# Attention's seventeen rounds written out, and the residual addition moved to the head of VectorE's step

## The diff under test

The helper that lays out the rounds no longer opens a hardware loop, so all 17 rounds are emitted one after the other on each of the five engines, with a constant round number in each. In VectorE's step, the residual addition, which falls in steps 3 and 7 of each window, is emitted ahead of the division by the softmax sum and the masking of the transposed probabilities, where it had come after both.

```diff
-        def bodies(eng, body):
-
-            body(Body(0, 0, 0))
-            body(Body(1, 0, 1))
-            with eng.Fori(2, HM - 1) as m:
-                body(Body(m, 0))
-            body(Body(HM - 1, 0, HM - 1))
-            body(Body(HM, 1, HM))
-            body(Body(HM + 1, 1, HM + 1))
-            with eng.Fori(HM + 2, NM - 1) as m:
-                body(Body(m, 1))
-            body(Body(NM - 1, 1, NM - 1))
-            body(Body(NM, 1, NM))
+        def bodies(body):
+
+            for m in range(NM + 1):
+                body(Body(m, 0 if m < HM else 1, m))
...
             def body(y):
                 for p in range(8):
                     for j in range(2):
+                        if residual_tile(y, p, j) is not None:
+                            residual(y, p, residual_tile(y, p, j))
                         u, jj = (p - 3, 1) if j == 0 else (p - 2, 0)
                         if y.here(u, 0):
                             divide(y, u, jj)
                         if y.here(p, 3):
                             mask_transposed(y, p, j)
-                        if residual_tile(y, p, j) is not None:
-                            residual(y, p, residual_tile(y, p, j))
```

More of the change, by code:

```diff
@@ L444, in body @@
                             sp.dma_start(xb[:], rows(x, r + 1)).then_inc(xb_landed, 16)
-            bodies(sp, body)
+            bodies(body)
             sp.wait_ge(x1t_evac, 2 * B)
@@ L600, in body @@
                             out_projection(y, p, s)
-            bodies(pe, body)
+            bodies(body)
             for t in range(NT):
@@ L694, in body @@
                             split_high(i, n)
-            bodies(act, body)
+            bodies(body)
             for t in range(NT):
@@ L769, in body @@
                         pool.tensor_tensor(tap0[:, 0:1], tap0[:, 0:1], tap0[:, 1:2], ALU.add).then_inc(tap_added, 1)
-            bodies(pool, body)
+            bodies(body)
             power(ve2, rs2, ve2_ready, rs2_ready, B)
@@ L962, in body @@
                             split_low(i, n)
-            bodies(dve, body)
+            bodies(body)
             ln2_stats(2 * B - 1, 1)
```

## The computation

```python
x = x + attn(layernorm(x))            # qkv projection, rope, 32 query and 8 key heads of 64, window 128, sinks
x = x + xattn(ctx, ctx, layernorm(x)) # causal long convolution of the outer products k_i * v_j, times q
x = x + layernorm(x) @ sum_r(factors[r]) / sqrt(8) + bias

# attn, per head:
logits = where(mask, -inf, q @ k.T * SM_SCALE)
m = max(logits); e = exp(logits - m)
w = e / (sum(e) + exp(sink - m))
out = (w @ v) @ out_w.T + out_b
```

## Baseline

| what | value |
|---|---|
| median of three runs | 2185.22 us (2184.93 to 2189.57) |
| profiled execution, its own time | 2187.89 us |
| its span in the trace | 2185.7 us |
| TensorE (PE) busy | 1988.6 us, 91% |
| VectorE (DVE) busy | 1610.8 us, 74% |
| ScalarE (ACT) busy | 935.4 us, 43% |
| GpSimd (POOL) busy | 771.3 us, 35% |
| idle of PE ahead of L574, ended by L895, whole span | 55.0 us, 48 waits |
| PE instructions in 1000 to 1100 us (round 9, written out, lies in it) | 865, busy 95.28 us |
| PE instructions in 1200 to 1300 us (looped rounds) | 835, busy 92.64 us |
| instructions loaded by the two instruction queues | 1.82 MB and 0.78 MB |

### Its profile

One profiled execution on the slowest core, in us unless ns is written; L12 is line 12 of the kernel. 1 busy time (PEld: TensorE's weight loads), 2 busy tenths in 40 slices (PEclk: granted clock), 3 DMA queues, 4 the chain that ended last, 5 costly groups with the idle time before them and its releaser, 6 DMA issues. The chain is left out here.

```text
span 2185.7 us, 49034 instructions
## 1 busy us (share of the span) xinstructions
PE 1988.6 (91%) x15488; PEld 1619.9 (74%) x15488; DVE 1610.8 (74%) x5784; ACT 935.4 (43%) x3481; POOL 771.3 (35%) x879
## 2 busy tenths in 40 slices
PE   5799999999999989899999999999996899999699
PEld 4688877787877867778778777878774677677587
DVE  4777777776777766667767676767774699999787
ACT  3454545454545444444544454544542222222233
POOL 2244334333333333323322232223330454454354
PEclk8999999999999999999999999999998899999799
DMA  5147111111111121211111111111112633333364
GB/s 184 51 102 150 51 59 48 49 61 56 49 50 49 66 85 56 72 36 68 49 50 49 50 50 56 53 51 49 50 50 66 225 90 86 85 88 88 105 226 157
DMA packets 73966, 170.37 MB, mean 78 GB/s; under 512 B 6928, under 2 KB 15632, under 8 KB 73632
## 3 DMA queue, kind: packets, MB, share of 16 engines
q1 hardware_dynamic: 64160, 146.80, 20.4%
q0 software_dynamic: 3840, 8.39, 2.1%
q10 hardware_dynamic: 5760, 12.59, 1.5%
HBM read 109.03 MB, written 50.41 MB: 73 GB/s over the span
## 5 line engine op out<-in xcount | busy, mean ns | idle before, releaser
L646 ACT ACTIVATE pr<-pr,mx 128x128 f32<-128x128 f32 x1024 | 399.0, 391 | 441.5 <-DVE mx L847 441.5
L717 POOL TENSOR_TENSOR m<-m,rope_sb 128x512 f32<-128x512 f32 x160 | 206.6, 1291 | 563.2 <-ACT m L633 563.2
L514 PE MATMUL wP<-xTh,wh 128*128 128x256 f32 x1280 | 380.5, 297 | 5.8 <-DVE xTl L807 3.5
L514 PE MATMUL wP<-xTl,wh 128*128 128x256 f32 x1280 | 366.1, 286 | 0.0
L514 PE MATMUL wP<-xTh,wl 128*128 128x256 f32 x1280 | 364.7, 285 | 0.0
L1095 PE MATMUL y<-kv,tap 128*128 128x288 f32 x1280 | 330.1, 414 | 27.4 <-DVE res L1143 9.3
L1095 PEld LDWEIGHTS y<-kv,tap 128*128 128x128 f32 x1280 | 240.5, 192 | 116.9 <-issue 24.3
L856 DVE TENSOR_TENSOR den<-ac,es 128x4 f32<-128x4 f32 x256 | 63.1, 246 | 302.0 <-ACT es L649 270.5
L574 PE MATMUL oP<-woh,oTh 128*128 128x512 f32 x512 | 223.3, 436 | 55.0 <-DVE x L895 55.0
L514 PEld LDWEIGHTS wP<-xTh,wh 128*128 128x128 f32 x1280 | 248.7, 194 | 8.5 <-issue 3.1
L514 PEld LDWEIGHTS wP<-xTl,wh 128*128 128x128 f32 x1280 | 248.6, 194 | 0.0
(11 more groups left out here) (108 smaller groups left out, 3781.8 us busy)
## 6 DMA issues: line engine op xcount, KB each, us to landing
tap<-padded_taps SPq DMA_DIRECT2D x64, 256.0 KB, 3.4
kk<-in_ctxt SPq DMA_DIRECT2D x64, 192.0 KB, 3.1
x_in<-in_x SPq DMA_DIRECT2D x16, 512.0 KB, 3.7
xt_split<-xTh SPq DMA_DIRECT2D x16, 512.0 KB, 3.1
xt_split<-xTl SPq DMA_DIRECT2D x16, 512.0 KB, 4.2
xb<-in_x SPq DMA_DIRECT2D x16, 512.0 KB, 4.5
fsum<-in_factors POOLq DMA_DIRECT2D x8, 1024.0 KB, 8.6
x_part_rows<-x SPq DMA_DIRECT2D x16, 512.0 KB, 3.1
```

The source lines that it names most:

```text
L514: last = pe.matmul(wP[:, h * T:(h + 1) * T], w[:, n, c, h * P:(h + 1) * P], a[:, s, c, :], start=(c == 0 and i == 0), stop=(c == KD - 1 an ...
L646: act.activation(pr[:, s, a, cols], pr[:, s, a, cols], ACT.Exp, bias=mx[:, s, i:i + 1], scale=-1.0, accum_out=ac[:, s, i:i + 1])
L717: pool.tensor_tensor(m2[:, s], m2[:, s], rope_sb[:, 1 if i == 0 else 0, 1:3], ALU.mult).then_inc(sin_ready, 1)
```

## On the chip

New time over old: 0.9767, so faster.

| kernel | median us | lowest to highest | runs |
|---|---|---|---|
| before | 2185.07 | 2184.65 to 2189.57 | 4 |
| changed | 2135.27 | 2133.17 to 2135.80 | 4 |

The ratio of the times is 0.9767, with a 95% interval of 0.9753 to 0.9782. The kernel is about 50 us faster. The forecast was 2119 us, 66 us faster, with a range of 2098 to 2143: the range holds the time, and a quarter of the expected gain did not come.

A forecast was written before the change was run, and what follows sets the result against it. The prediction took TensorE to set the pace in attention, so its idle time counts: 2185 - 33 (loop jumps) - 35 (wait for oP) = 2117 us, with 2119 put as likeliest and a range of 2098 to 2143 us.

The forecast's parts named there:

- The jumps: Attention loops: eight jumps back, each 2.97 us of TensorE idle plus about 1.1 us of slower matmuls; 33 us saved.
- No stalls in written-out code: New straight rounds: no gaps expected; opposite case, loading stalls cost 123 us, ending about 2240 us; chance of slower 0.03.
- The wait for oP: Output projection: TensorE waits 55.0 us over the span for the residual addition; placing that first was counted to win 35.
- the 1.8 us: VectorE's step shown: the residual addition, placed first, ends 1.8 us earlier, more than the mean wait of 1.2 us.
- Nothing in between is needed by it: VectorE's step shown: the residual addition needs nothing between the division's start at 504.42 and its own at 506.22 us.
- come 0.6 us later, but TensorE needs them only a step on: VectorE's step: division and mask are delayed 0.6 us by the addition placed first, but TensorE needs them a step later.
- the 37 waits: TensorE between 300 and 1600 us: waits for the residual addition before the next half output projection, 43.7 us in all.
- counted 35: New order: 35 of 55 us won, the rest partly becoming waits for masked scores or normalised rows.

## Review

### Why the prediction was right in sign and in the loops, and too high for the order

**What made the kernel faster.** About two thirds of the 50 us come from the loops' jumps, and the rest from the new place of the residual addition. With the rounds written out alone the kernel took 2151.38 us, 36 us less than the 2187.39 us of the kernel before in the same session; with the new order alone it took 2169.61 us, 18 us less. Both together took 2135.27 us, against 2185.07 us.

**The jumps: right in mechanism and in sum.** The prediction said that TensorE stands still for about 3 us at each of eight jumps back and then runs some 1.1 us late at the slower pace, 33 us in all. In the traces, the ten looped rounds were 34 us longer in sum than the same rounds written out, and a kernel with two jumps instead of eight lost 8.1 us in the steps around them. The single jumps are not alike, and the sum was met partly by luck: five with both the idle time and the slower pace cost 4.6 to 5.0 us, more than the 4.1 us of the prediction, and the other three 2.5 to 3.7 us. Two of these three, the first two of the first loop, show no idle time of TensorE itself; the third (at 1130.72 us) shows 2.84 us of it but no slower pace. The slower pace is the lower level of TensorE's clock: behind the idle time that ended at 511.65 us the granted clock was 0.50 from 512 to 515 us (1.2 of 2.4 GHz), and matmuls started 0.21 us apart; from 503 to 506 us it was 1.00, and they started 0.12 us apart. The Trainium skill states a cause in "Runtime: NRT & Kernel Launch", Instruction fetch mechanics: a taken branch whose target is outside the few pages of code that the engine holds must wait until that page is fetched. The idle time at the jumps, 2.7 to 3.1 us on TensorE where it is seen and 3.7 to 4.2 us on VectorE, fits this; the fetch itself is in no row, and the two instruction queues moved the same 1.82 and 0.78 MB in both kernels. What else a loop brings, such as wait values computed in registers, was small: looped rounds without a jump or a slow step were 0.2 to 0.4 us longer than the same rounds written out in the new order, and in the old order the one first-sweep round of this kind was no longer at all (97.2 against 97.4 us).

**No stalls in written-out code: right.** Ten more rounds of straight code were as fast as the second and the last but one of the seventeen, which had been straight already, and no wait of TensorE at a start of a round ended in "issue".

**The wait for oP, the bank that the residual addition frees, goes: right.** It fell from 55.0 to 7.5 us. (The 504.42 us given for the start of the division is that of the softmax sum, with which the step begins; the 1.8 us stand.)

**"Nothing in between is needed by it", and the division and the mask "come 0.6 us later, but TensorE needs them only a step on": this step failed.** A window has eight steps, 0 to 7, and the addition falls in steps 3 and 7. The claim was read from one step 7, and there it holds: TensorE's step 7 became 0.9 us shorter in both sweeps. But of the 37 waits that the prediction counted, 11 with 14.6 of the 43.7 us stood in step 3, ten of these in the first sweep. There the addition needs one thing that stood between: GpSimd's addition of the output bias to the residual rows, which ended 2.5 us after VectorE had reached the head of the step. In the old order VectorE spent that time ahead of the division: 1.48 us waiting for the input of the softmax sum, and 0.99 us in the sum itself, which took 0.15 to 0.17 us where no GpSimd work ran beside it. In the new order VectorE stood there for 2.46 us, then did the addition, and then its division took 1.91 us instead of 0.88, because GpSimd's rope multiplication began inside it. Counted from TensorE's transposes of the same step, the mask began 5.73 us after them (525.30 - 519.57) and not 4.01 as before (534.88 - 530.87): 1.7 us later in place of 0.6, and TensorE waited for it (31.6 us in the whole span against 21.2) and for the masked scores (15.7 against 6.7). In the first sweep this ate nearly the whole gain of the order: with all rounds written out a round became 0.3 us shorter by it, in the second sweep, which has no such bias addition, 1.9 us. The prediction had expected that part of the 55 us would turn into other waits and counted 35; 17.8 were measured.

With the bias addition moved ahead of the sink addition on GpSimd, and nothing else, the wait disappeared, the division of that step was back at 0.88 us, and the kernel took 2114.98 us, 20.3 us less than the changed kernel. That is near the 17 us missing of the 35, but it is not the order's gain alone. Steps 3 and 4 of TensorE together were 13.0 us in the kernel before, 13.7 in the changed one and 12.0 with the bias addition moved: about two fifths of the gain are what the new order had lost, and the rest is about the wait of 1.11 us for oP that step 3 had in the old order. There the bias addition held up the softmax sum by 0.8 us (0.99 against 0.15), and with it the residual addition, so most of that wait may have gone without the new order too; this is argued from the row, as moving the bias addition with the residual addition in its old place was not run. Nor was it measured how the loss divides between the wait and the longer division, since both went together.

**The collision.** GpSimd's rope multiplication began during 19 of the changed kernel's 256 divisions. In 15 of them, where it began within the first 0.5 us, the division took 1.9 us; in the other four it began after 0.6 us or later, and they took 0.88 us, as did all of the 220 that overlapped with no GpSimd work. The Trainium skill says in "SBUF — State Buffer", Who interferes with whom, that VectorE and GpSimd share one pair of ports as an exclusive lock, held for a whole instruction, and names this kind of scalar operation among those that can take it. The trace agrees: 1.91 - 0.88 = 1.03 us is most of the 1.33 us of the multiplication, and one of the division's four instructions carries the delay (1.32 us, the others 0.29).

### What to carry to other kernels

Before an instruction is moved to the head of an in-order engine's step, list all that it waits for, in every stage in which it runs, and not only the one step in view: what was covered by the instructions ahead of it becomes a stop for everything behind. Then look at which producer on another engine should move up with it. A loop with a long body, such as these, can be priced from the trace by the steps around each jump back, with the slow pace that follows, and not by one jump times their number; and the rounds next to the loop that are already written out show whether straight code has stalls of its own.

### What the runs showed that was not expected

A collision between VectorE and GpSimd costs by its place as well as by its size: 1.03 us in step 3 came with a longer step of TensorE, while about 0.8 us in step 2 (1.66 against 0.88 us, eleven times, with the bias addition moved) left TensorE's step at 6.2 us. In round 1, where the collision of step 2 grew to 2.7 us (3.58 us for the division in one window, 2.85 us for the softmax sum in the other), that step too became 1.2 us longer. At the first two jumps of the first loop TensorE's transposes started without idle time (at 307.69 us for the first) while VectorE stood for 4.17 and 3.96 us; those jumps cost 2.5 and 3.7 us. So the engines do not pay at a jump together, and only what reaches TensorE counts.
